# First attention's results turned by VectorE in blocks and stored as rows; the second projection adds them from SBUF

### Which function is being tuned?

```python
h = relu(layernorm(x))
q, k, v = split_heads(h @ Wq + bq), split_heads(h @ Wk + bk), split_heads(h @ Wv + bv)
scores = q @ k.T / sqrt(32) + beta * adj            # masked where adj is 0
x = x + merge_heads(softmax(scores) @ v)            # layer 0
h = relu(layernorm(x))
q, k, v = heads of h @ Wq.T, h @ Wk.T, h @ Wv.T + bv
a = softmax(q @ k.T * 384**-0.5 + adj)
x = x + merge_heads(a @ v) @ Wo.T + bo              # layer 1
```

### Which lines change?

The first attention keeps its multiply into `out_t`. One tile later VectorE transposes `out_t` (128x256) in blocks of 32x32 into the new buffer `out_rows`, and four transfers (one for each head) store it to a new DRAM tensor `attended_rows` in pieces of 32 features (128 bytes). The second attention stores as before. The second projection loads rows of `attended_rows` (1,536 bytes each) where it loaded `attended_t`, VectorE adds them straight from SBUF, and TensorE's transposes of attention's results with their PSUM buffer are gone.

```diff
--- before.py
+++ after.py
@@ -49,6 +49,7 @@
         self.v = nc.dram_tensor("v_rows", [GROUPS, P, NT * P], F32).ap()
         self.o = nc.dram_tensor("attended_t", [SLOTS, P, CHUNK], F32).ap()
         self.inverses = nc.dram_tensor("inverse_sums", [GROUPS * CHUNKS, HG * QT, P], F32).ap()
+        self.rows = nc.dram_tensor("attended_rows", [B, N, D], F32).ap()
         self.x1 = nc.dram_tensor("x_between", [B, N, D], F32).ap()
 
 
@@ -120,8 +121,8 @@
 
     def attended(self):
 
-        return (self.mask[:].rearrange("p i n -> p (i n)").rearrange("p (s n) -> p s n", n=CHUNK),
-                self.spare(0, NT * D + 3 * KD * D, CHUNKS * CHUNK).rearrange("p (s n) -> p s n", n=CHUNK))
+        return (self.mask[:].rearrange("p i n -> p (i n)")[:, 0:NT // 2 * D].rearrange("p (t d) -> p t d", d=D),
+                self.spare(0, NT * D + 3 * KD * D, NT // 2 * D).rearrange("p (t d) -> p t d", d=D))
 
     def last_rows(self, i):
 
@@ -223,8 +224,7 @@
             parts = shared.k_st[:].rearrange("p (i s) n -> p i s n", i=2)
             v_out = m.sb("v_out", [P, 2, KD, NT // 2, P])
             first_x = shared.first_rows()
-            att_pair, att_last = shared.attended()
-            att_ps = m.ps("att_ps", [P, 2, HALF])
+            attended = shared.attended()
         xs = [first_x, shared.other_rows(layer)]
         h_ts.append(m.sb("h_t1", [P, 2, KD, N], F32R))
         turn_ps = m.ps("turn_ps", [P, 2, HALF])
@@ -237,7 +237,6 @@
             scaled = m.sem("scaled")
         else:
             att_loaded = [m.sem(f"att_loaded{c}") for c in range(CHUNKS)]
-            att_turned = m.sem("att_turned")
             x_added = m.sem("x_added")
             x1_stored = m.sem("x1_stored")
         stats_done = m.sem("stats_done")
@@ -363,10 +362,8 @@
         def _(pool):
             def load_att(e, c):
 
-                slots = scratch.o[e * (KD * CHUNKS) + LATE:(e + 1) * (KD * CHUNKS) + LATE].rearrange("s p n -> p s n")
-                pool.wait_ge(att_turned, NT * (e - 1) + (c + 1) * QT)
-                pool.dma_start(att_pair[:, c:2 * CHUNKS:CHUNKS], slots[:, c:2 * CHUNKS:CHUNKS]).then_inc(att_loaded[c], 16)
-                pool.dma_start(att_last[:, c], slots[:, 2 * CHUNKS + c]).then_inc(att_loaded[c], 16)
+                pool.wait_ge(x_added, NT * (e - 1) + (c + 1) * QT)
+                pool.dma_start(attended[c // 2][:, c % 2 * QT:(c % 2 + 1) * QT], scratch.rows[e, c * CHUNK:(c + 1) * CHUNK].rearrange("(t p) d -> p t d", p=P)).then_inc(att_loaded[c], 16)
 
             def load_x(e, i):
 
@@ -403,7 +400,7 @@
                     load_x(1, i)
 
                 for i in range(2):
-                    pool.wait_ge(out_stored[i], 16 * (GROUPS * CHUNKS // 2))
+                    pool.wait_ge(out_stored[i], 16 * HG * (GROUPS * CHUNKS // 2))
                 for e in range(B):
                     for i in range(PIECES):
                         store_x1(e, i)
@@ -488,8 +485,11 @@
                 elif t == 0:
                     dve.wait_ge(x_loaded[e % 2], 16 * PIECES * ((e + 1) // 2 + layer * (B // 2 - 1 + e % 2)))
                 if layer == 1:
-                    dve.wait_ge(att_turned, e * NT + t + 1)
-                    nc.vector.tensor_tensor(x[:, t], x[:, t], att_ps[:, t % 2, 0:D], ALU.add).then_inc(x_added, 1)
+                    if t == 0 and e == 0:
+                        dve.wait_ge(shared.att_loaded, 32)
+                    elif e and t % QT == 0:
+                        dve.wait_ge(att_loaded[t // QT], 16 * e)
+                    nc.vector.tensor_tensor(x[:, t], x[:, t], attended[t * 2 // NT][:, t % (NT // 2)], ALU.add).then_inc(x_added, 1)
                     dve.wait_ge(x_added, e * NT + t + 1)
                 nc.vector.bn_stats(stats[:, t], x[:, t]).then_inc(stats_done, 1)
 
@@ -607,19 +607,6 @@
 
         @block.tensor
         def _(pe):
-            def turn_att(e, t):
-                if t == 0 and e == 0:
-                    pe.wait_ge(shared.att_loaded, 32)
-                elif e and t % QT == 0:
-                    pe.wait_ge(att_loaded[t // QT], 32 * e)
-                if e * NT + t >= 2:
-
-                    pe.wait_ge(x_added, e * NT + t - 1)
-                for g in range(KD):
-                    att = att_pair[:, g * CHUNKS + t // QT] if g < 2 else att_last[:, t // QT]
-                    last = nc.tensor.transpose(att_ps[:, t % 2, g * P:(g + 1) * P], att[:, (t % QT) * P:(t % QT + 1) * P], ident[:])
-                last.then_inc(att_turned, 1)
-
             def turn_h(e, t):
                 pe.wait_ge(h_ready, e * NT + t + 1)
                 if e * NT + t >= 2:
@@ -660,15 +647,10 @@
 
             if layer == 0:
                 pe.wait_ge(shared.ident_loaded, 16)
-            else:
-                for t in range(6):
-                    turn_att(0, t)
             for t in range(3):
                 turn_h(0, t)
             for t in range(NT):
                 multiply_v(0, t)
-                if layer == 1 and t + 6 < NT:
-                    turn_att(0, t + 6)
 
                 if t == 0:
                     turn_h(0, 3)
@@ -683,9 +665,6 @@
                     else:
                         multiply_v(e, n)
                     if e + 1 < B:
-                        if layer == 1:
-                            for t in looks(e, slot):
-                                turn_att(e + 1, t)
                         for t in turns(e, slot):
                             turn_h(e + 1, t)
     return m.sems, qk_stored, v_stored
@@ -712,6 +691,8 @@
         inverse_t = m.sb("inverse_t", [P, 2, HD])
         divisor = m.sb("divisor", [P, 2, CHUNK])
         out_t = m.sb("out_t", [P, 2, CHUNK])
+        if layer == 0:
+            out_rows = m.sb("out_rows", [P, 2, CHUNK])
         s_ps = m.ps("s_ps", [P, 2, N])
         t_ps = m.ps("t_ps", [P, T_BANKS, HALF])
         o_ps = m.ps("o_ps", [P, HALF])
@@ -737,6 +718,7 @@
         spread_turned = m.sem("spread_turned")
         out_ready = m.sem("out_ready")
         out_stored = [m.sem(f"out_stored{i}") for i in range(2)]
+        divided = m.sem("divided") if layer == 0 else out_ready
         if layer == 1:
             flagged = m.sem("flagged")
             flags_turned = m.sem("flags_turned")
@@ -744,6 +726,7 @@
             parts_low = m.sem("parts_low")
         QK_IN = 16 * 4
         GROUPS_PAST, ENTRIES_PAST = layer * GROUPS, layer * B
+        OUT = 16 * HG if layer == 0 else 16
         LAST = GROUPS * TILES
         LAST_CHUNK = GROUPS * CHUNKS
         BLOCKS = P // HD
@@ -780,7 +763,15 @@
 
             def store(d):
                 sp.wait_ge(out_ready, d + 1)
-                sp.dma_start(scratch.o[d + LATE], out_t[:, d % 2]).then_inc(out_stored[d % 2], 16)
+                if layer == 1:
+                    sp.dma_start(scratch.o[d + LATE], out_t[:, d % 2]).then_inc(out_stored[d % 2], 16)
+                    return
+
+                r, c = d // CHUNKS, d % CHUNKS
+                b, g = r // KD, r % KD
+                for j in range(HG):
+                    sp.dma_start(scratch.rows[b, c * CHUNK:(c + 1) * CHUNK, g * P + j * HD:g * P + (j + 1) * HD].rearrange("(a l) f -> l a f", l=HD),
+                                 out_rows[j * HD:(j + 1) * HD, d % 2].rearrange("p (a f) -> p a f", f=HD)).then_inc(out_stored[d % 2], 16)
 
             def store_inverse(d):
 
@@ -797,10 +788,8 @@
             def load_for_projections():
                 weights_in, x_in = following
                 sp.wait_ge(shared.bias_ready, B * NT)
-                first = scratch.o[LATE:LATE + KD * CHUNKS].rearrange("s p n -> p s n")
-                pair, last = shared.attended()
-                sp.dma_start(pair, first[:, 0:2 * CHUNKS]).then_inc(shared.att_loaded, 16)
-                sp.dma_start(last, first[:, 2 * CHUNKS:]).then_inc(shared.att_loaded, 16)
+                for half, into in enumerate(shared.attended()):
+                    sp.dma_start(into, scratch.rows[0, half * HALF:(half + 1) * HALF].rearrange("(t p) d -> p t d", p=P)).then_inc(shared.att_loaded, 16)
                 for half in range(2):
                     load_first_rows(sp, shared, shared.first_rows(), x_in, half)
                 for k in V_FIRST:
@@ -848,7 +837,7 @@
                 if c == 1 and r == GROUPS - 2:
 
                     for i in range(2):
-                        sp.wait_ge(out_stored[i], 16 * (KD * CHUNKS // 2))
+                        sp.wait_ge(out_stored[i], OUT * (KD * CHUNKS // 2))
                     sp.wait_ge(negated, (GROUPS - KD) * TILES)
                     if layer == 0:
                         load_for_projections()
@@ -934,14 +923,24 @@
             def divide(d):
                 dve.wait_ge(pv_done, d + 1)
                 if d >= 2:
-                    dve.wait_ge(out_stored[d % 2], 16 * (d // 2))
+                    if layer == 0:
+                        dve.wait_ge(out_ready, d - 1)
+                    else:
+                        dve.wait_ge(out_stored[d % 2], OUT * (d // 2))
```

(17 more changed lines are left out.)

### Where does the old version spend its time?

One profiled execution on the slowest core, in us unless ns is written; L12 is line 12 of the kernel. 1 busy time (PEld: TensorE's weight loads), 2 busy tenths in 40 slices (PEclk: granted clock), 3 DMA queues, 4 the chain that ended last, 5 costly groups with the idle time before them and its releaser, 6 DMA issues. The chain is left out here.

```text
span 3666.2 us, 86832 instructions
## 1 busy us (share of the span) xinstructions
PE 3618.1 (99%) x31685; PEld 2871.2 (78%) x31685; DVE 3162.2 (86%) x5865; ACT 2926.7 (80%) x5373; POOL 802.9 (22%) x406
## 2 busy tenths in 40 slices
PE   8999999999999999999899999999999999999999
PEld 7887777777777777777788877777777777777779
DVE  6665999999999999999766579999999999999976
ACT  3224999999999999999422279999999999999972
POOL 2223444353526262710222100000000000000017
PEclk9999999999999999999999999999999999999999
DMA  7765435353534343434588744444344434343529
GB/s 253 266 238 202 144 97 151 93 152 88 156 94 147 104 143 108 136 107 125 198 316 317 262 143 135 135 115 142 109 136 115 135 106 134 110 141 100 145 79 331
DMA packets 338631, 569.01 MB, mean 155 GB/s; under 512 B 60448, under 2 KB 244512, under 8 KB 338208
## 3 DMA queue, kind: packets, MB, share of 16 engines
q1 hardware_dynamic: 324768, 517.74, 45.0%
q0 software_dynamic: 13440, 45.62, 3.8%
HBM read 386.21 MB, written 176.94 MB: 154 GB/s over the span
## 5 line engine op out<-in xcount | busy, mean ns | idle before, releaser
L921 DVE CUSTOM_DVE_ANT_0 rows_attend<-s_ps_attend,bias_shared 128x1024 f32<-128x1024 f32 x1536 | 1842.6, 1218 | 56.3 <-PE s_ps_attend L1005 4.0
L880 ACT ACTIVATE rows_attend<-rows_attend,neg_max_attend 128x1024 f32<-128x1024 f32 x1536 | 1783.3, 1161 | 5.1 <-DVE neg_max_attend L921 5.1
L1018 PEld LDWEIGHTS t_ps_attend<-ident_shared,rows_attend 128*128 128x128 f32 x12288 | 1403.9, 141 | 324.2 <-ACT rows_attend L880 164.7
L1018 PE MATMUL t_ps_attend<-ident_shared,rows_attend 128*128 128x128 f32 x12288 | 1616.3, 274 | 4.2 <-ACT rows_attend L880 2.0
L768 ACT COPY probs_attend<-t_ps_attend 128x512 f32<-128x512 f32 x1920 | 1118.0, 583 | 125.8 <-PE t_ps_attend L1018 125.0
L1005 PE MATMUL s_ps_attend<-k_st_shared,q_st_shared 128*128 128x512 f32 x3072 | 1090.1, 436 | 8.7 <-PEq L203 4.4
L768 DVE COPY probs_attend<-t_ps_attend 128x512 f32<-128x512 f32 x1152 | 792.1, 688 | 133.6 <-PE t_ps_attend L1018 133.1
L1032 PE MATMUL o_ps_attend<-probs_attend,v_attend 128*32 128x256 f32 x12288 | 742.2, 382 | 1.8 <-DVE probs_attend L768 1.8
L1032 PEld LDWEIGHTS o_ps_attend<-probs_attend,v_attend 128*32 128x32 f32 x12288 | 361.0, 109 | 335.9 <-issue 138.5
L1005 PEld LDWEIGHTS s_ps_attend<-k_st_shared,q_st_shared 128*128 128x128 f32 x3072 | 465.3, 192 | 11.9 <-issue 10.4
L636 PE MATMUL unit_ps_project<-h_t_project,w_parts_project 128*128 128x512 f32 x1728 | 429.3, 398 | 0.0
(11 more groups left out here) (64 smaller groups left out, 1414.7 us busy)
## 6 DMA issues: line engine op xcount, KB each, us to landing
q_st_shared<-q_parts SPq DMA_DIRECT2D x768, 128.0 KB, 3.0
k_st_shared<-k_parts SPq DMA_DIRECT2D x768, 128.0 KB, 2.7
bias_shared<-in_adj SPq DMA_DIRECT2D x128, 512.0 KB, 6.5
q_parts<-bias_shared SPq DMA_DIRECT2D x24, 1024.0 KB, 4.3
k_parts<-bias_shared SPq DMA_DIRECT2D x24, 1024.0 KB, 4.1
v_attend<-v_rows SPq DMA_DIRECT2D x48, 512.0 KB, 3.8
attended_t<-out_t_attend SPq DMA_DIRECT2D x192, 128.0 KB, 1.7
q_parts<-k_st_shared SPq DMA_DIRECT2D x24, 1024.0 KB, 5.0
```

The source lines that it names most:

```text
L880: nc.scalar.activation(rows[:, n % 4], rows[:, n % 4], ACT.Exp, bias=neg_max[:, n // TILES % 2, t:t + 1], scale=-1.0, accum_out=row_sums[: ...
L921: nc.vector.tensor_tensor_reduce(out=rows[:, n % 4], in0=s_ps[:, n % 2], in1=shared.bias_of(layer, b)[:, q], scale=-1.0, scalar=BIG, op0=A ...
L1018: last = nc.tensor.transpose(t_ps[:, (2 * n + half) % T_BANKS, k * P:(k + 1) * P], rows[:, n % 4, half * HALF + k * P:half * HALF + (k + 1 ...
```

### What were the times without the change?

| what | value |
|---|---|
| time, median of 3 | 3666.89 us |
| time of the profiled execution | 3667.95 us |
| its span | 3666.2 us |
| TensorE matmul busy | 3618.1 us, 99% |
| TensorE weight load busy | 2871.2 us, 78% |
| VectorE busy | 3162.2 us, 86% |
| ScalarE busy | 2926.7 us, 80% |
| transfers on queue 1 | 324768 packets, 517.74 MB, 45.0% of 16 engines' span |
| transfers from 600 to 1600 us | 122 GB/s |
| transfers from 450 to 1000 us | share 0.42, 124 GB/s |

### Faster or slower?

The edit hardly moved the run time (+0.16%).

The changed kernel took 3673.86 us, the median of 16 runs (3667.51 to 3678.46), against 3666.8 us of the kernel before (16 runs): a ratio of 1.0016, with a 95% interval of 1.0009 to 1.0022. It became slower, by some 7 us.

A forecast was written before the change was run, and what follows sets the result against it. The prediction took TensorE's weight loader to bound the second projection. From 3,667 us it took 19 us gained there, added 3 us for first-attention transposes and 2 us at that stage's end: 3,653 us, range 3,641 to 3,674 us.

The forecast's parts named there:

- TensorE's turned tiles: Second projection: each transposed tile of attention's results costs about 0.40 us, 64 about 26 us; 24 us counted as removable.
- The 5 us taken off for full transfers: Second projection: transfers already 0.92 busy at 326 GB/s would hold back 5 us of the 24 us gain.
- the forecast had 19: Second projection: net gain of 19 us, from 24 us for removed tiles less 5 us for nearly full transfers.
- the longer start: End of the first attention's stage: the last transpose and four issues instead of one add about 2 us.
- The failed step: First attention: VectorE's transpose fits in its 0.68 us idle per chunk, costing 0.03 us in each of 96 chunks, 3 us.
- I put the transpose at 0.43 us: First attention: estimated time of VectorE's 128x256 transpose, from a 211 ns 128x32 transpose and a 401 ns 128x256 multiply.
- several microseconds of slack everywhere: First attention: 98,304 stores of 128 bytes instead of 12,288 of 1 KB fit, as transfers are 0.42 busy.
- The strongest way to the other side: First attention: tight coupling lands VectorE's 0.43 us whole on every chunk, 41 us against at most 24 gained: 3,684 us.

### Why was the prediction wrong?

The forecast was 3,653 us, the measurement 3673.86 us, against 3666.8 us before: slower where it said faster. The upper end of its range, 3,674 us, just holds the number; the direction was wrong.

The main cause of the measured outcome is VectorE's new transpose at its place in the first attention. With the second projection changed and neither the transpose nor the small stores, the kernel took 3650.44 us; with the transpose added alone, 3664.02 us; with the small stores added alone, 3653.83 us; with both, 3673.86 us. So the transpose is the larger part of the loss, 13 us; with it and without the small stores the kernel took about what it took before. The gain of some 17 us was real, and was more than lost ahead of it.

- That TensorE's turned tiles bound the second projection, and that their removal shortens it, was right. The term was mis-sized: 0.40 us a tile came from a unit of 2.00 us, but units that follow each other directly stand 2.10 us apart (25.20 us for twelve, before and after the change), so a tile is worth 0.33 us, as entries at 40.2 us against 42.8 us show. 64 tiles are 21 us, not 26. The prediction also named the weight loader as the limit. It was the products: from 1900 to 2000 us before the change the matmul side was busy for all 100 us and the loader for 87.39.
- The 5 us taken off for full transfers had no ground that the traces show: in the changed kernel TensorE was busy all the time from 1850 to 2090 us, also while the transfers moved 337 GB/s (1900 to 2000 us). The two errors met, which was luck: with neither the transpose nor the small stores the stage was 17.8 us shorter (319.3 to 301.5 us, from the last multiply of the first attention to the stage's last units), where the forecast had 19. With the whole change it was 15.1 us shorter, so the longer start cost 2.7 us, where the forecast had 2.
- The failed step: that VectorE's transpose fits in the time in which it waits for TensorE, and costs 0.03 us a chunk, 3 us in all. The first attention lost 21.5 us. A chunk is 8 tiles and takes 14.72 us. VectorE's 0.68 us of idle time in it lie nearly all in one place, at tile 6; the transpose stood at tile 3, ahead of a score for which VectorE was only 0.27 us early. Idle time at one place of a loop doesn't pay for work at another when the two are joined through a double buffer: the score came 0.13 us later, a steady chunk took 14.87 us in place of 14.72 to 14.73 us, and 13 us went that way. With the same transpose put at tile 6, and the small stores issued behind the divisor's loads, the steady chunk was 14.73 us and the kernel took 3659.16 us. The rest of the loss there came with the small stores: 3.4 us when they are added alone, and 5.5 us that only both together cost.
- The size was right and the place was passed over: I put the transpose at 0.43 us, and 441 ns were measured. The page "VectorE: DVE Perf Modes" of the Trainium skill, section "The three transpose paths", says that this transpose works in independent blocks of 32x32 and not across them; the trace shows what the kernel makes of it, four stores behind each transpose, one for each head's 32 partitions, that put the blocks in order.
- TensorE has a wait that looks as if it could absorb such a delay, and it can't. The profile shows 0.41 us behind each values product as a wait for ScalarE. It stayed 0.41 us when the product began later, and ScalarE had been done 0.31 to 0.44 us before it ended. The 32 products themselves take 1.93 us against 1.45 us for their weight loads, which fits the gap; TensorE had nothing there to absorb a delay with.
- The prediction gave the small stores several microseconds of slack everywhere. That held for the steady chunks, which stayed at 14.72 us with the small stores alone, and failed behind large loads. There the four stores took up to 4.55 us to issue where in a quiet chunk they take 1.8 us, and the divisor's load, which stands behind them in the same queue, came late by 1.88 us in one chunk and by 4.1 us in another, where it was 1.3 us late in the kernel before. The page "DMA: Bandwidth & Descriptors" of the Trainium skill, section "Specifications", has 512 bytes as the least size for full rate. By that the small stores would have been the likelier culprit. They did take more of the transfer engines' time (last section), but with them alone the steady chunks stayed as they were.
- The strongest way to the other side, as the prediction put it, was that VectorE's whole 0.43 us land on every chunk, which would have made 3,684 us. The mechanism, a tight coupling, was the right one; a third of the 0.43 us came through in each chunk, and the rest of the loss came with the small stores.

### What carries over to other kernels?

Before work goes onto an engine that has idle time, find where in the loop the idle time lies and whose release is next behind the new work; the same instruction cost a steady chunk 0.14 us at one tile, 13 us in all, and almost nothing three tiles later. A wait that the profile shows behind many short matmuls may be those matmuls still running, so check whether it shrinks when its start is late, and whether the engine that it names had already finished, before counting it as slack. In a queue that issues in order, a store that waits for a later event, or that issues slowly, also delays every load behind it: look at the chunks in which large loads run, not at the mean.

### What did the runs show of the hardware that was not expected?

The small pieces cost the transfer engines little. From the kernel before to the changed one, queue 1 went from 324768 to 414880 packets with the same bytes, and from 45.0% of 3666.2 us to 46.5% of 3673.6 us on 16 engines, 58 us more on each. The figure isn't sharp: between kernels that differ in the small stores alone it was 40 us without the transpose (44.9% of 3645.1 us to 45.9% of 3652.0 us) and 76 us with it (44.6% of 3660.5 us to 46.5% of 3673.6 us). Over 90624 more packets in each of these pairs that is some 7 to 13 ns of one engine for each packet. Their price showed in the issue as well: in a quiet chunk four stores of 256 pieces each held the issuing queue for 1.8 us, and one store of 128 pieces 0.36 us. Behind eight loads of 512 KB and four more loads the four stores took 4.55 us with the transpose and 3.27 us without it, and one store of 128 pieces took 0.34 us. Why the four take longer there stays open.
